# Retention written out: decay applied as the weights leave PSUM, sums by halving, no division, mean-free weights, batched inverse roots

### Which function is being tuned?

```python
Q = _xpos(jnp.einsum('bsd,hde->bhse', X, W_Q), False)
K = _xpos(jnp.einsum('bsd,hde->bhse', X, W_K), True)
V = jnp.einsum('bsd,hde->bhse', X, W_V)
scores = jnp.einsum('bhse,bhte->bhst', Q, K)
p = jax.nn.softmax(scores, axis=-1) * Dmat[None]
Y = jnp.einsum('bhst,bhte->bhse', p, V)
Y = jnp.moveaxis(Y, 1, 2).reshape(b, s, H * DH)
Yg = Y.reshape(-1, H, DH)
mu = Yg.mean(axis=-1, keepdims=True)
var = Yg.var(axis=-1, keepdims=True)
Yn = ((Yg - mu) * jax.lax.rsqrt(var + 1e-05)).reshape(-1, H * DH)
Yn = (Yn * gn_weight + gn_bias).reshape(b, s, H * DH)
G = X @ W_G
swish = G * jax.nn.sigmoid(G)
return swish * Yn @ W_O
```

### What was edited?

It rewrites `retention` alone. The exponents go to TensorE undecayed, laid out by pairs of heads, and VectorE multiplies with the decay as it copies the turned weights out of PSUM (`fade`). The class token's weights of four images are gathered in one tile, turned once per group, and mixed with four matmuls per group. GpSimd sums the exponents by adding halves (`total`, `total_rest`). There is no division: the eps of the head norm is scaled by the squared sum instead. Weights are made mean-free at the start (across channels for all six, within heads for V), so the centring steps of `y` and the token norm's subtraction are gone; the token norm's scale comes in through a scaled identity when TensorE turns the tokens. Inverse roots are taken by eleven dependent VectorE steps for four groups at a time; head norm and gating are GpSimd's, and ScalarE squares and copies `y`. `swish` is kept for 10 groups instead of all. The hardware loops are unrolled; output follows eight ticks behind instead of five, statistics nine instead of seven. The core of the diff (the steps `total`, `divide`, `center`, `head_norm` and `affine` of VectorE, `power` of GpSimd and `keep_pt` of ScalarE go out too, as listed above):

```diff
+        decay, decay_cls = m.sb("t_decay", [2 * NP, HP, S]), m.sb("t_decay_cls", [128, G, S])
...
+        xt = [m.sb(f"t_xt{i}", [D, G, C]) for i in range(3)]
...
+        ex = [m.sb(f"t_ex{i}", [S, G, HP, 2 * S]) for i in range(2)]
+        p_cls = [m.sb(f"t_pcls{i}", [S, G, 32]) for i in range(2)]
...
+                def scaled_identity(p):
+                    wait(dve, s["x_turned"], (p - PARTS + 1) * NB)
+                    nc.vector.tensor_tensor(diag[p % PARTS][:], bc(ident_cls[:], 1, PART), bc(st["rstd"][:, p * PART:(p + 1) * PART], 2, C),
+                                            ALU.mult).then_inc(s["diag_made"], 1)
...
-                def norm(g, p, j2):
-                    wait(dve, s["x_turned"], g - 1)
-                    normalise(nc, xn[p], st, g * G, G).then_inc(s["normed"], 1)
...
+                def fade(g, j):
+                    n = g * G + j
+                    dve.wait_ge(s["p_turned"], n + 1)
+                    wait(dve, s["mixed"], n - 1)
+                    last = nc.vector.tensor_tensor(pt[n % 2][:], turned_p[:, 0:HP, :], decay[:], ALU.mult)
+                    if j == G - 1:
+                        last = nc.vector.tensor_tensor(pt_cls[:], bc(turned_p[:, HP, :], 1, G), decay_cls[:], ALU.mult)
+                    last.then_inc(s["pt_kept"], 1)
+
+                def keep_v_cls(g):
+                    wait(dve, s["mixed"], (g - 1) * G)
+                    nc.vector.tensor_tensor(v_cls[g % 2][:], cls_values, own[:], ALU.mult).then_inc(s["v_cls_ready"], 1)
+
+                def variance(g):
+                    wait(dve, s["root_steps"], ROOT * (g // NB - 1))
+                    dve.wait_ge(s["summed"], g + 1)
+                    nc.vector.tensor_reduce(tot[:], part[g % 2][:], X, ALU.add).then_inc(s["totalled"], 1)
+                    dve.wait_ge(s["squared"], g + 1)
+                    nc.vector.tensor_reduce(ss[:], sq[:], X, ALU.add).then_inc(s["squares_added"], 1)
+                    dve.wait_ge(s["totalled"], 2 * g + 1)
+                    nc.vector.scalar_tensor_tensor(out=tot_sq[:], in0=tot[:], scalar=EPS, in1=tot[:], op0=ALU.mult, op1=ALU.mult).then_inc(s["totalled"], 1)
+                    dve.wait_ge(s["squares_added"], g + 1)
+                    dve.wait_ge(s["totalled"], 2 * g + 2)
+                    nc.vector.scalar_tensor_tensor(out=ve[g // NB % 2][:, g % NB, :], in0=ss[:], scalar=1.0 / DH, in1=tot_sq[:],
+                                                   op0=ALU.mult, op1=ALU.add).then_inc(s["ve_ready"], 1)
+
+                def head_roots(q):
+                    dve.wait_ge(s["ve_ready"], (q + 1) * NB)
+                    wait(dve, s["yh_ready"], (q - 1) * NB)
+                    inverse_root(nc, dve, rs[q % 2][:].rearrange("p a b -> p (a b)"), ve[q % 2][:].rearrange("p a b -> p (a b)"), root[:],
+                                 s["root_steps"], q * ROOT)
...
+                for t in range(NG + LAST + 1):
+                    if t % NB == 0 and t // NB + 1 < B // PART:
+                        scaled_identity(t // NB + 1)
+                    run(shift, t - 2, 0)
+                    run(rotate_q, t - 1)
+                    run(fade, t - 3, 1)
+                    run(variance, t - 4)
+                    if t % NB == NB - 1 and 4 <= t < NG + 4:
+                        head_roots(t // NB - 1)
+                    run(shift, t - 2, 1)
+                    run(rotate_k, t - 1)
+                    run(fade, t - 3, 2)
+                    run(shift, t - 2, 2)
+                    run(statistics, t - 9)
+                    run(fade, t - 3, 3)
+                    run(shift, t - 2, 3)
+                    run(add, t - 8)
+                    run(fade, t - 2, 0)
+                    run(keep_v_cls, t - 2)
+                    run(gate, t - 1)
...
+                def head_norm(g):
+                    pool.wait_ge(s["root_steps"], (g // NB + 1) * ROOT)
+                    wait(pool, s["y_turned"], g)
+                    nc.gpsimd.tensor_tensor(yh[:], y[g % YB][:], bc(rs[g // NB % 2][:, g % NB, :], 2, DH), ALU.mult).then_inc(s["yh_ready"], 1)
...
+                def total(g):
+                    e = ex[g % 2][:].rearrange("p a i c -> p (a i) c")
+                    pool.wait_ge(s["exped"], (g + 1) * G)
+                    wait(pool, s["p_turned"], (g - 1) * G)
+                    ends = e[:, :, 0::2 * S - 1].rearrange("p (j i) a -> p j i a", i=HP)
+                    nc.gpsimd.tensor_copy(p_cls[g % 2][:, :, 0:NH].rearrange("p j (i a) -> p j i a", a=2), ends).then_inc(s["cls_gathered"], 1)
+                    keys = e[:, :, 1:2 * S - 1].rearrange("p i (a k) -> p i a k", a=2)
+                    nc.gpsimd.tensor_tensor(half[:].rearrange("p (i a) k -> p i a k", a=2), keys[:, :, :, 0:32], keys[:, :, :, 32:NP], ALU.add).then_inc(s["halved"], 1)
...
+                def total_rest(g):
+                    r = part[g % 2]
+                    wait(pool, s["totalled"], 2 * g - 2)
+                    pool.wait_ge(s["cls_gathered"], g + 1)
+                    nc.gpsimd.tensor_copy(r[:, :, 8].rearrange("p (j h) -> p j h", h=NH), p_cls[g % 2][:, :, 0:NH])
+                    pool.wait_ge(s["halved"], 2 * g + 1)
+                    nc.gpsimd.tensor_tensor(quarter[:], half[:, :, 0:16], half[:, :, 16:32], ALU.add).then_inc(s["halved"], 1)
+                    pool.wait_ge(s["halved"], 2 * g + 2)
+                    nc.gpsimd.tensor_tensor(r[:, :, 0:8], quarter[:, :, 0:8], quarter[:, :, 8:16], ALU.add).then_inc(s["summed"], 1)
...
-                def fade(j):
-                    def step(g, p, j2):
-                        n, q = g * G + j, j % 2
-                        pool.wait_ge(s["exped"], n + 1)
-                        wait(pool, s["p_turned"], n - 3)
-                        nc.gpsimd.tensor_tensor(pd[j][:].rearrange("p (a b) c -> p a b c", a=2), ex[j][:, :, :, 1:S], decay[:, :, :, 1:S], ALU.mult)
-                        nc.gpsimd.tensor_tensor(pd_cls[j][:].rearrange("p (a b) -> p a b", a=2), ex[j][:, :, :, 0], decay[:, :, :, 0],
-                                                ALU.mult).then_inc(s["decayed"], 1)
...
+                def gated(g):
+                    pool.wait_ge(s["u1_ready"], g + 1)
+                    wait(pool, s["out_made"], g)
+                    nc.gpsimd.tensor_tensor(u[:], u1[:], swish[:, g % SW, :], ALU.mult).then_inc(s["u_ready"], 1)
+
+                for t in range(NG + LAST):
+                    run(head_norm, t - 8)
+                    run(add_q, t - 1)
+                    run(total, t - 3)
+                    run(gated, t - 8)
+                    run(add_k, t - 1)
+                    run(total_rest, t - 3)
...
+                def square(g):
+                    act.wait_ge(s["mixed"], g * G + G)
+                    wait(act, s["squares_added"], g)
+                    nc.scalar.activation(sq[:], p_y[g % 2][:], ACT.Square).then_inc(s["squared"], 1)
+
+                def keep_y(g):
+                    wait(act, s["yh_ready"], g - YB + 1)
+                    nc.scalar.copy(y[g % YB][:], p_y[g % 2][:]).then_inc(s["y_kept"], 1)
...
+                    nc.scalar.activation(ex[g % 2][:, j].rearrange("p (a b) (c k) -> p a (b c) k", a=2, c=2), lg[n % 2][:], ACT.Exp).then_inc(s["exped"], 1)
...
-                def keep_pt(j):
-                    def step(g, p, j2):
-                        n, q = g * G + j, j % 2
-                        act.wait_ge(s["p_turned"], n + 1)
-                        wait(act, s["mixed"], n - 1)
-                        nc.scalar.copy(pt[q][:], p_t[:, 0:NH // 2, :])
-                        nc.scalar.copy(pt_cls[q][:], p_t[0:NH, NH // 2, :]).then_inc(s["pt_kept"], 1)
...
+                for t in range(NG + LAST):
+                    run(square, t - 4)
+                    run(keep_y, t - 4)
+                    run(exponent, t - 2, 0)
+                    run(scale_y, t - 8)
+                    run(exponent, t - 2, 1)
+                    run(mask_k, t - 1, 0)
+                    run(exponent, t - 2, 2)
+                    run(mask_k, t - 1, 1)
+                    run(keep_v, t - 1)
+                    run(gate_tanh, t - 1)
+                    run(exponent, t - 2, 3)
+                    run(keep_x, t)
...
+                for i in range(G):
+                    last = nc.tensor.matmul(pm0[:, i * D:(i + 1) * D], cmat[:], raw[:, i, :], start=True, stop=True)
+                last.then_inc(s["centred"], 1)
+                for i in range(G, len(names)):
+                    last = nc.tensor.matmul(pm1[:, (i - G) * D:(i - G + 1) * D], cmat[:], raw[:, i, :], start=True, stop=True)
+                last.then_inc(s["centred"], 1)
+                pe.wait_ge(s["w_kept"], 2)
...
+                def turn_p(g, j):
+                    n = g * G + j
+                    pe.wait_ge(s["exped"], n + 1)
+                    wait(pe, s["pt_kept"], n)
+                    if j == 1:
+                        pe.wait_ge(s["v_cls_ready"], g + 1)
+                    for i in range(HP):
```

(212 more changed lines are left out.)

211 lines of the change are left out of this document (73 added, 138 removed).

### What does the profiler show before the change?

One profiled execution on the slowest core, in us unless ns is written; L12 is line 12 of the kernel. 1 busy time (PEld: TensorE's weight loads), 2 busy tenths in 40 slices (PEclk: granted clock), 3 DMA queues, 4 the chain that ended last, 5 costly groups with the idle time before them and its releaser, 6 DMA issues. The chain is left out here.

```text
span 1814.5 us, 30499 instructions
## 1 busy us (share of the span) xinstructions
PE 1614.9 (89%) x9750; PEld 1224.4 (67%) x9750; DVE 1413.7 (78%) x2605; ACT 993.8 (55%) x2094; POOL 848.9 (47%) x764
## 2 busy tenths in 40 slices
PE   6999977785989968999999999989687999999998
PEld 5777757674984745566556555565477877777777
DVE  6888868874763778999989889897555787878886
ACT  6666635552224425554554555554132877878786
POOL 0000001113860015777766777676540666767675
PEclk9999989996559979999988989898585999999999
DMA  9989910001430000000000000000010544444442
GB/s 353 341 324 342 339 37 0 0 1 49 112 101 24 1 17 1 1 1 0 0 0 0 0 0 0 0 0 1 1 47 7 126 93 100 95 95 102 100 97 50
DMA packets 68759, 134.30 MB, mean 74 GB/s; under 512 B 26594, under 2 KB 39411, under 8 KB 62396
## 3 DMA queue, kind: packets, MB, share of 16 engines
q1 hardware_dynamic: 68668, 133.15, 24.6%
HBM read 124.31 MB, written 8.82 MB: 73 GB/s over the span
## 5 line engine op out<-in xcount | busy, mean ns | idle before, releaser
L1506 POOL TENSOR_TENSOR n_hsp<-n_hs,n_hsp 128x512 fp32r<-128x512 f32 (+1 forms) x204 | 277.1, 1361 | 174.1 <-ACT n_hsp L1569 168.0
L1525 DVE TENSOR_TENSOR n_hs<-n_ph,n_gate 128x512 f32<-128x512 f32 (+1 forms) x272 | 175.7, 660 | 84.0 <-ACT n_ph L1563 77.3
L1589 PE MATMUL n_ph<-n_xs,n_w 128*128 128x512 f32 (+1 forms) x816 | 232.2, 394 | 5.7 <-DMA n_b<-in_b2m 4.4
L1589 PE MATMUL n_py<-n_hsp,n_w 128*128 128x512 f32 (+1 forms) x816 | 226.2, 386 | 0.3 <-POOL n_hsp L1506 0.2
L1038 POOL TENSOR_TENSOR t_pd<-t_ex,decay 65x512 f32<-65x512 f32 x128 | 191.2, 1494 | 32.6 <-ACT t_ex L1095 32.6
L1563 ACT ACTIVATE n_ph<-n_ph,n_b 128x512 f32<-128x512 f32 (+1 forms) x272 | 174.7, 642 | 52.3 <-PE n_ph L1589 51.6
L404 POOL TENSOR_TENSOR a_pr<-a_ex,a_inv 65x260 f32<-65x260 f32 x32 | 19.7, 616 | 392.0 <-DVE a_inv L387 392.0
L1049 POOL TENSOR_TENSOR t_rs<-t_ve,minus_half 65x16 f32<-65x16 f32 x64 | 187.7, 2933 | 25.2 <-DVE t_ve L988 24.8
L137 DVE TENSOR_TENSOR tok_xl<-tok_x,tok_xh 128x2560 fp32r<-128x2560 f32 (+2 forms) x80 | 171.6, 2179 | 23.7 <-ACT tok_xh L131 23.7
L1589 PEld LDWEIGHTS n_ph<-n_xs,n_w 128*128 128x128 f32 x816 | 149.6, 192 | 47.0 <-DVE n_hs L1525 13.5
L1569 ACT CAST n_hsp<-n_hs 128x512 fp32r<-128x512 f32 (+1 forms) x272 | 162.1, 596 | 25.1 <-DVE n_hs L1525 23.3
(11 more groups left out here) (219 smaller groups left out, 3542.7 us busy)
## 6 DMA issues: line engine op xcount, KB each, us to landing
tok_x<-in_patches SPq DMA_DIRECT2D x48, 1280.0 KB, 5.7
n_gate<-gates_by_expert SPq DMA_DIRECT2D x60, 512.0 KB, 4.9
tok_x<-in_patches SPq DMA_DIRECT2D x16, 768.0 KB, 5.2
weighted_rows<-r_woh SPq DMA_DIRECT2D x16, 260.0 KB, 3.5
selt<-weighted_rows SPq DMA_DIRECT2D x16, 260.0 KB, 3.0
out<-n_ho SPq DMA_DIRECT2D x32, 130.0 KB
n_gate<-gates_by_expert SPq DMA_DIRECT2D x8, 320.0 KB, 5.1
r_idxb<-chosen_rows SPq DMA_DIRECT2D x16, 130.0 KB
```

The lines of the kernel that those rows point to most:

```text
L1506: nc.gpsimd.tensor_tensor(hsp[n % HB][1][:, c], hs[n % HS][:, c], hsp[n % HB][0][:, c], ALU.subtract).then_inc(low_by_pool, 1)
L1525: nc.vector.tensor_tensor(hs[n % HS][:, c], p_h[n % 4][:, c], gate[e // 2][:, e % 2, c], ALU.mult).then_inc(scaled, 1)
L1589: ins = nc.tensor.matmul(out, w[i], x[j], start=first and i + j == 0, stop=last and i == 1)
```

### How fast was the old version?

| what | before |
|---|---|
| time, median of 3 runs (lowest, highest) | 1812.2 us (1799.24, 1818.26) |
| profiled execution: its own time; its span | 1816.3 us; 1814.5 us |
| granted TensorE clock, mean | 0.895 |
| busy: PE, DVE, ACT, POOL | 1614.9, 1413.7, 993.8, 848.9 us |
| matmuls of the scores, first to last start | 675.2 to 1279.1 us |

### What was expected?

The prediction took TensorE as retention's limit, with a period of 17.2 us saving 54 us over 32 groups; 15 us back for drain and start left some 40 us, giving 1772 us, between 1738 and 1812 us.

### What happened to the run time?

Run time went up by 1.4%.

The kernel takes 1836.0 us (median of 4 runs, 1831.0 to 1839.7) against 1815.2 us before (median of 4 runs, 1799.2 to 1818.4): a ratio of 1.0142 with a 95% interval of 1.0087 to 1.0197, so it is slower by 1.4%.

The account below looks back on a forecast made before the run.

Parts of the forecast that it names:

- the period falls from 18.9 to 17.2 us: Retention, per group of four images: likely period 17.2 us, saving 1.7 us times 32 groups, or 54 us.
- TensorE becomes the limit: Retention: VectorE is relieved most while TensorE hardly changes; TensorE's busy share gives 17.4 us per group.
- its waits on VectorE shrink: TensorE in retention: its waits on VectorE, the token turn's (39.3 us) among them, shrink but do not vanish.
- The relief: VectorE in retention: sums, token norm, centring, division, head norm and gating go, copies and roots come; 4 us less per group.
- Its way to a slower kernel: Decay copy behind maximum and shift, halving before key addition: 1 us more waits per group gives 1860 us; slower chance 0.10.
- it hardly changes: TensorE's work in retention: three small turns fewer, two passes more in turning the tokens.
- 15 us were set aside for start and drain: Three more groups drain singly at about 4 us each; centring weights adds a few us before the first tick.
- the decay copy costs about 415 ns: VectorE in retention: four copies out of PSUM per group at about 415 ns, 1.7 us per group or 53 us in all.

### Why was the prediction wrong?

The forecast was 1772 us, faster by some 40; the kernel got slower, 1836 us.

1. **Main cause.** Each group's variance step on VectorE has two tiny operations with two inputs in SBUF. In the changed kernel they coincide with GpSimd's new halving of the exponents (2389 ns) and the gating behind it, and are held until these end: together 83.2 us over the 32 groups, for about 12 us of own work. They stand ahead of the second image's maximum, for which TensorE then waits: 115.5 us for the shift, 8.8 before the change. Moving only the halving behind the key addition brought the kernel to 1734.7 us, 101 us less; leaving out only the two operations gave 1723.4 us; moving variance and roots behind the fourth image's decay copy, where GpSimd's halving is over, gave 1699.7 us, 6.5% faster than the kernel before. The Trainium skill, SBUF — State Buffer, section "Who interferes with whom", says that a VectorE instruction with two SBUF inputs contends with a GpSimd instruction that reads SBUF, that the contention is an exclusive lock in which the order of issue decides who blocks, and that a reduction never contends. The trace agrees: in one tick the 65x32 product, started 0.27 us behind the halving, ended at 963.96 us, the halving at 963.91, and the reduction next to it took its usual 0.67 us.
2. **The step that failed.** The sum said that the period falls from 18.9 to 17.2 us, since VectorE has 4 us less to do per group, TensorE becomes the limit and its waits on VectorE shrink. The relief was sized well, but the hold-up ate much of it: from the first to the last scores VectorE was busy for 532.3 us before the change and 456.8 after, 2.4 us less per group, and for 394.9 us, 4.3 us less per group, once the halving was moved. The wait at the turn of the tokens did shrink (39.3 to 3.2 us), but the wait for the shift grew from 8.8 to 115.5, and the period stayed 18.9. The forecast priced every new step by its size and none by what GpSimd does at that moment. Its way to a slower kernel named VectorE's queue and GpSimd's halving, but through the decay copies and a late key addition. With those copies back on ScalarE (decay left out) the kernel took 1817.4 us, 19 us less, and TensorE still waited 107.6 us.
3. **The clock rose when the hold-up went.** With the halving moved the two operations took 62.3 us less, but the kernel 101. From the first to the last scores it took 509.5 us instead of 605.4, 95.9 less. TensorE's wait for the shift accounts for 60.8 of these, and its busy time, with the same work, for 34.3 (478.7 to 444.3 us); between 700 and 1150 us the granted clock was 0.97 instead of 0.89. In one tick of the changed kernel it was 0.50, that is 1.2 GHz, for 2 us right after a wait of 2.87 us. That the waits are what lowers the clock is argued, not shown: the kernel before idled TensorE for only 55.2 of its 603.9 us and ran at 0.90, the one with the halving moved for 65.2 of 509.5 us and ran at 0.96.
4. **TensorE's work was mis-sized.** The forecast said that it hardly changes, and took TensorE's busy share, 92% of 18.9 us or 17.4 us per group, as the new limit; its period of 17.2 us lay even below that, without a reason given. Between 700 and 1150 us TensorE was busy 356.4 us instead of 409.1, at the same period and a slightly lower clock (0.89 instead of 0.92): 2.2 us less per group. The class token's mixing fell from 59.3 to 35.0 us, its turns from 30.2 to 7.9 and its values from 51.0 to 13.8, while the turn of the tokens grew from 14.4 to 34.3. So 17.4 us was no floor: with variance moved the period was 14.9 us.
5. **Right.** 15 us were set aside for start and drain, 12 of them for the drain. The sum came out well, its parts less so. The first scores came 4.9 us later, and from the last scores to the last output matmul passed 39.9 us instead of 31.8, so 8.1 more: 13.0 us together. With the 1.5 us by which the middle grew this is 14.5 of the 14.7 us of the profiled span. That the decay copy costs about 415 ns (418 measured) held too.

### What carries over to other kernels?

Before work is moved between VectorE and GpSimd, lay both queues side by side: a VectorE operation of 0.18 us with two SBUF inputs took 2.2 us here when GpSimd had just begun one of 2.39 us. A row whose mean is far above what its size asks for is the sign (2035 ns for 65x32 elements here). Look at what the other engine ends at that moment, and then move one of the two; here that left the work as it was and gave back 101 us or more. A hold-up weighs most where the engine at the limit waits behind it: with 25.0 us for the two operations behind the fourth image's decay copy the kernel took 1699.7 us, with 20.9 us ahead of the second image's maximum 1734.7.

### What did the runs show of the hardware?

- The hold-up ends with GpSimd's work, whatever the VectorE operation's own size, and it strikes what starts second. With the decay copies back on ScalarE, the first of the two 65x32 operations started just ahead of the halving (0.08 us at 1054.79) and took 178 ns; the second, behind it, took 2917 (medians), more than the halving's 2389, since it mostly also sat out the 0.72 us of gating that followed.
- VectorE operations with one input in PSUM were not held. With the two operations left out, the shift (starting at 975.64 us) and the two rotations of the keys (976.25 and 976.59) ran during a halving from 974.66 to 977.06 and took their usual 0.69 and 0.42 us. The integer `TENSOR_SCALAR` of the root, with a single SBUF input, was held in the same kernel: 2.08 us, where it took 281 ns on average in the changed kernel.
- Eight passes of the class token's values, four matmuls that write 32 rows each, took 0.42 us together at 954.47 us, though the mean of one is 289 ns: they overlap. The row of that tick's timeline:

```profile
954.47 0.42 PE L1235 MATMUL t_pt<-t_wc,t_xt 128*32 128x128 f32 x8
```
